# Six normalisations of a decoder: the squared channel halves are added on GpSimd, and TensorE makes one variance product per tile

### What is the reference?

```python
def _layernorm(x, axis=-1, eps=1e-05):
    m = jnp.mean(x, axis=axis, keepdims=True)
    v = jnp.var(x, axis=axis, keepdims=True)
    return (x - m) / jnp.sqrt(v + eps)

x = _layernorm(x + _L0_attn_ref(x, ...))
x = _layernorm(x + _L0_xattn_ref(x, ...))
x = _layernorm(x + _L0_ffn_ref(x, ...))
x = _layernorm(x + _L1_attn_ref(x, ...))
x = _layernorm(x + _L1_xattn_ref(x, ...))
x = _layernorm(x + _L1_ffn_ref(x, ...))
```

### What does the change do?

GpSimd also adds the two squared channel halves of each tile, for all eight tiles, into a new buffer of two tiles, and counts them in a new semaphore, both_done. TensorE makes one variance product per tile from that sum. ScalarE's wait before it writes the square buffer again is now for both_done. GpSimd's order is halves(1), halves(2), squares(0), halves(3), squares(1), and so on.

```diff
@@ -104,24 +104,38 @@
     st = Stage(nc, name)
     xsum = st.sb("x_sum", [P, 2, W])
     sq = st.sb("square", [P, 2, C, W])
+    sqsum = st.sb("square_sum", [P, 2, W])
     ln = st.sb("var_log", [P, 2, W])
     rs = st.sb("inverse", [P, 2, W])
     ps_mean = [st.ps(f"mean{k}") for k in range(3)]
     ps_var = [st.ps(f"var{k}") for k in range(3)]
     sum_done, mean_done, cen_done, sq_done, var_done = (
         st.sem(n) for n in ("sum_done", "mean_done", "cen_done", "sq_done", "var_done"))
+    both_done = st.sem("both_done")
     ln_done, rs_done, norm_done, stored = (st.sem(n) for n in ("ln_done", "rs_done", "norm_done", "stored"))
     x_here = [st.sem(f"x_here{t}") for t in range(NT)] if x_in is not None else None
     cols = [slice(t * W, (t + 1) * W) for t in range(NT)]
     with nc.Block() as block:
         @block.gpsimd
         def _(pool):
-            for t in range(1, NT):
+            def halves(t):
                 if t >= 3:
                     pool.wait_ge(mean_done, t - 1)
                 if x_in is not None:
                     pool.wait_ge(x_here[t], 16)
                 pool.tensor_tensor(xsum[:, t % 2, :], xf[:, 0, cols[t]], xf[:, 1, cols[t]], ALU.add).then_inc(sum_done, 1)
+
+            def squares(t):
+                pool.wait_ge(sq_done, t + 1)
+                if t >= 2:
+                    pool.wait_ge(var_done, t - 1)
+                pool.tensor_tensor(sqsum[:, t % 2, :], sq[:, t % 2, 0, :], sq[:, t % 2, 1, :], ALU.add).then_inc(both_done, 1)
+
+            halves(1)
+            for t in range(NT):
+                if t + 2 < NT:
+                    halves(t + 2)
+                squares(t)
 
         @block.tensor
         def _(pe):
@@ -139,12 +153,10 @@
                 mm.then_inc(mean_done, 1)
 
             def var(t):
-                pe.wait_ge(sq_done, t + 1)
+                pe.wait_ge(both_done, t + 1)
                 if t >= 3:
                     pe.wait_ge(ln_done, t - 2)
-                for c in range(C):
-                    mm = pe.matmul(ps_var[t % 3][:], mean_w[:], sq[:, t % 2, c, :], start=c == 0, stop=c == C - 1)
-                mm.then_inc(var_done, 1)
+                pe.matmul(ps_var[t % 3][:], mean_w[:], sqsum[:, t % 2, :], start=True, stop=True).then_inc(var_done, 1)
 
             for t in range(NT + 1):
                 if t < NT:
@@ -178,7 +190,7 @@
             def square(t):
                 act.wait_ge(cen_done, t + 1)
                 if t >= 2:
-                    act.wait_ge(var_done, t - 1)
+                    act.wait_ge(both_done, t - 1)
                 act.activation(sq[:, t % 2, :, :], xf[:, :, cols[t]], ACT.Square).then_inc(sq_done, 1)
 
             def inverse(t):
```

### What does the profiler show before the change?

One profiled execution on the slowest core, in us unless ns is written; L12 is line 12 of the kernel. 1 busy time (PEld: TensorE's weight loads), 2 busy tenths in 40 slices (PEclk: granted clock), 3 DMA queues, 4 the chain that ended last, 5 costly groups with the idle time before them and its releaser, 6 DMA issues. The chain is left out here.

```text
span 5136.5 us, 57288 instructions
## 1 busy us (share of the span) xinstructions
PE 4086.6 (80%) x16590; PEld 2408.7 (47%) x16606; DVE 2923.6 (57%) x6381; ACT 1995.4 (39%) x4207; POOL 735.0 (14%) x783
## 2 busy tenths in 40 slices
PE   5566656665665556779898989799988999999999
PEld 3344444443544433437575757333333444444443
DVE  4999999999999936947574747333342000000001
ACT  5444444444444225835353535455542111111112
POOL 1222322322322211011010100011110000000000
PEclk7666666666666568979897989899999999999999
DMA  0000000000000010010000000000002000000000
GB/s 19 6 8 9 7 8 9 7 8 9 7 7 7 7 43 26 0 33 1 1 1 1 1 1 0 21 0 0 0 0 90 0 0 0 0 0 0 0 0 33
DMA packets 41576, 47.69 MB, mean 9 GB/s; under 512 B 5791, under 2 KB 34001, under 8 KB 40352
## 3 DMA queue, kind: packets, MB, share of 16 engines
q1 hardware_dynamic: 39264, 44.31, 2.5%
q0 software_dynamic: 1024, 0.28, 0.2%
q10 hardware_dynamic: 1088, 0.84, 0.1%
HBM read 36.47 MB, written 8.39 MB: 9 GB/s over the span
## 5 line engine op out<-in xcount | busy, mean ns | idle before, releaser
L411 DVE SCALAR_TENSOR_TENSOR all_x<-ffn_bank,ffn_row_scales,all_x 128x512 f32 (+1 forms) x16 | 12.0, 750 | 972.7 <-PE ffn_bank L367 972.7
L346 PE MATMUL ffn_bank<-ffn_hidden_a,ffn_h 128*128 128x512 f32 x1024 | 440.8, 592 | 0.0
L358 PE MATMUL ffn_bank<-ffn_hidden_b,ffn_h 128*128 128x512 f32 x1024 | 440.8, 592 | 0.0
L2452 DVE TENSOR_TENSOR mesa_far_products<-mesa_far_products 128x128 f32<-128x128 f32 (+22 forms) x656 | 423.0, 645 | 3.5
L2444 DVE TENSOR_TENSOR mesa_far_products<-mesa_U 128x1760 f32<-128x1760 f32 (+3 forms) x224 | 403.6, 1802 | 0.0
L346 PEld LDWEIGHTS ffn_bank<-ffn_hidden_a,ffn_h 128*128 128x128 f32 x1024 | 194.6, 190 | 244.9 <-issue 243.0
L358 PEld LDWEIGHTS ffn_bank<-ffn_hidden_b,ffn_h 128*128 128x128 f32 x1024 | 194.6, 190 | 244.9 <-issue 244.9
L1583 DVE TENSOR_REDUCE nsa_top<-nsa_scores 128x4 f32<-128x256 f32 (+2 forms) x384 | 181.7, 528 | 210.4 <-PE nsa_scores L1302 210.4
L1882 PE MATMUL mesa_bank<-mesa_identity,mesa_k_beta 128*128 128x128 f32 x64 | 21.2, 435 | 327.7 <-ACT mesa_solution L2032 327.7
L1941 PE MATMUL mesa_bank<-mesa_identity,mesa_o_normed 128*128 128x128 f32 x64 | 22.0, 447 | 311.2 <-POOL mesa_o_normed L2271 311.2
L2271 POOL TENSOR_TENSOR mesa_weights<-mesa_weights,all_x 128x512 f32<-128x512 f32 x128 | 244.9, 1931 | 110.4 <-ACT mesa_weights L2082 110.1
(11 more groups left out here) (455 smaller groups left out, 8932.2 us busy)
## 6 DMA issues: line engine op xcount, KB each, us to landing
mesa_x_chunk<-in_x SPq DMA_DIRECT2D x32, 128.0 KB, 2.5
mesa_x_residual<-in_x SPq DMA_DIRECT2D x32, 128.0 KB, 2.5
x_out<-mesa_wo_out SPq DMA_DIRECT2D x32, 128.0 KB, 2.2
all_x<-x_out SPq DMA_DIRECT2D x8, 512.0 KB, 7.9
ffn_h<-in_h1T SPq DMA_DIRECT2D x1, 4096.0 KB, 15.8
ffn_h<-in_h2T SPq DMA_DIRECT2D x1, 4096.0 KB, 24.9
x_out<-all_x SPq DMA_DIRECT2D x8, 512.0 KB, 3.1
nsa_mask_float<-in_nsa_mask SPq DMA_DIRECT2D x8, 136.0 KB, 2.1
```

The lines of the kernel that those rows point to most:

```text
L346: mm = pe.matmul(ps[4 + m % 2][:], h1[:, c, m * P:(m + 1) * P], ha[:, c, :], start=c == 0, stop=c == CI - 1)
L358: mm = pe.matmul(ps[4 + m % 2][:], h2[:, c, m * P:(m + 1) * P], hb[:, c, :], start=c == 0, stop=c == CI - 1)
L2452: a = step(dve.tensor_tensor(far_p[:, 0:half * size, :], far_p[:, 0:half * size, :], far_p[:, (left - half) * size:left * size, :], ALU.add))
```

### What were the times without the change?

| | |
|---|---|
| time, median of 3 | 5141.13 us |
| the profiled execution's own time | 5138.61 us |
| its span in the trace | 5136.5 us |
| PE busy | 4086.6 us (80%) |
| DVE busy | 2923.6 us (57%) |
| ACT busy | 1995.4 us (39%) |
| POOL busy | 735.0 us (14%) |
| a variance pass, PE, in each normalisation | 592 ns median, 32 of them |
| a sum of halves, POOL, in the last one | 1278 ns median, 7 of them |

### What happened to the run time?

The edit cost 0.79% of the run time.

The kernel takes 5177.75 us (median of six runs, 5166.7 to 5185.69) against 5136.73 us for the kernel before (six runs): the ratio is 1.0079, 95% interval 1.0062 to 1.0097, or 41 us more. The profiled execution took 5171.91 us.

What follows compares the result with a forecast made beforehand. The loop over two tiles, previously binding together with TensorE, was to bind alone at about 5.7 us: +1.4 us in three turns, +1.0 at the start, 0.9 back at the end, +9 us in six normalisations: 5150 us, between 5138 and 5164.

Steps and rivals of the forecast that it cites:

- A time within 0.3% of the kernel before: Whole kernel: the outcome given the highest chance, 0.69, against 0.05 for faster and 0.26 for slower.
- the longer loop: Loop over two tiles through TensorE, VectorE, ScalarE, now GpSimd: grows by 0.47 us to about 5.7 us.
- the granted clock: TensorE's busy share falls to about half, clock too; loop products take twice as long, about 5180 us; slower: chance 0.26.
- neither binds: Per tile of 2.85 us, GpSimd's additions take 2.56 us and VectorE's operations 2.5 us, so neither sets the pace.
- The saving: On TensorE, two passes (0.86 us) leave the loop, giving it time to spare; last variance product 0.9 us sooner.

### Why was the prediction wrong?

The prediction said 5150 us, 9 us more; the kernel takes 5177.75 us, 41 us more. A time within 0.3% of the kernel before was held likeliest, and the loss is 0.79%.

**The main cause.** GpSimd is held while VectorE scales; of the three causes, beside the longer loop and the granted clock, it is the one whose removal gave most back. In the changed kernel three of the seven sums of halves in the last normalisation (two or three in the others) run beside VectorE's scaling, whose two operands both lie in SBUF, and take 2.25 to 2.31 us instead of 1.27. A sum that began at 5145.57, just behind a scaling that ran from 5145.52 to 5146.75, ended at 5147.88, 1.13 us after the scaling. With the inverse root in PSUM, so that the scaling reads only one operand from SBUF, the longest sum takes 1.29 us and the kernel is 24 us over the kernel before instead of 41 (ratio 1.0039, 1.0027 to 1.005): 17 of the 41 us. The same edit to the kernel before changes nothing (1.0002). Of the 17, some 13 are the hold itself: from the third variance product to the eighth each of the six normalisations takes 16.1 us with the holds and 13.9 without, at full clock in both. The other 4 came with the clock, which also stood higher without the holds, or are scatter; these runs don't part them. The Trainium skill, "SBUF — State Buffer", section "SBUF: two separate sides", states this rule: GpSimd and a VectorE operation with two SBUF inputs lock a shared pair of ports, "whichever ... starts first gets the pair for the whole instruction", and the other waits. The traces agree both ways: where GpSimd was first, the scaling took 2.30 us. They differ a little in the size: the held sum ended 1.13 us after the scaling, less than the 1.27 us that it takes alone.

**The step that failed: "GpSimd's two additions take 2.56 us of the new 2.85 us per tile ... so neither binds."** The prediction gave each addition 1.28 us and so kept GpSimd off the critical path. They take 1.27 and 2.25 us when one of them meets the scaling, and then GpSimd sets the pace: in the last normalisation variance products stood 3.50 and 3.44 us apart (5145.66, 5149.16, 5152.60) where 2.85 was forecast and 2.62 was measured before. The price of 1.28 us came from the kernel before, where GpSimd made one sum per tile, which ran before or beside the centring (it reads its mean from PSUM) and met a scaling with its last 0.2 us at most; the price was right and the neighbour changed. The profile page of the kernel before held a hint: GpSimd's products of two operands, of the same 128x512 shape, in the first attention (line 2271) averaged 1931 ns; what stretched them there was not tested.

**The granted clock was given as the strongest way to a loss, with about 5180 us.** TensorE's busy share would fall to half, the clock with it, and the products in the loop would take twice as long. The time came out near that number, but for the greater part for other reasons, and the nearness is luck. The clock did fall: in five normalisations it was 0.91 to 1.00 before and 0.79 to 0.90 after. But in the middle of the loop, where TensorE waited some 1.5 us before a variance product again and again, the products kept their 1.12 us; slow ones stood at the start of a normalisation (there in the kernel before too, in three of these five), around the first variance product and at the last one. In the last normalisation TensorE waited 2.89 us for the first sum of squares; the product behind it took 1.79 us instead of 1.12 and the passes that followed stood 0.85 us apart instead of 0.43, 1.2 GHz for 2.4. With two idle products put into that pause, in five of the six normalisations, the kernel was 33 us over the kernel before instead of 41, and with the inverse root in PSUM as well 14 instead of 24. So 8 to 10 us are the clock's in that pause; in both pairs the 95% intervals overlap, so the size is rough. All that the clock cost can be estimated from the five normalisations of the profiled executions: of their 31.9 us more, 11.0 are the holds (2.2 us each) and 9.0 the longer loop (1.8 us each, below), which leaves 11.9 for slower products. The clock then weighs about as much as the holds alone, and some 3.5 of it went with them: without the holds the five took 17.4 us more than before, 9.0 of them the loop. The Trainium skill, "TensorE: Matmul & The Clock Gate", section "HAM oscillation — how this bites in real kernels", describes TensorE's work that starts slow again behind a wait, there one for a transfer; the trace agrees for this wait on GpSimd, though not in every execution: with the inverse root in PSUM the product behind the same 2.89 us took 1.13 us.

**The longer loop was right in kind and nearly in size.** The loop runs from a variance product over the mean product, the centring and the square to the variance product two tiles on, and GpSimd's sum of squares now lies in it. The forecast was 5.7 us for two tiles, where it had been 5.24, and 1.5 us more per normalisation. With the inverse root in PSUM and the two idle products in the first pause, both, variance products stand 5.74 us apart (5.24 before), and a normalisation at full clock takes 29.1 us against 27.3. That 1.8 us, six times, is 11 of the 14 us by which this kernel is still over the kernel before; the 3 us left are within the interval, and what the clock has in them is open.

**The saving was worth nothing.** TensorE makes 34 passes in a normalisation instead of 50, 16 x 0.43 = 6.9 us less work at full clock. Before, TensorE and the loop set the pace together, so the engine that gained time only waited longer, and the slower clock took back most of its busy time (18.5 to 22.3 us for 34 passes, 22.5 to 25.2 for 50).

### What carries over to other kernels?

Before moving work to GpSimd, ask what VectorE runs beside it: price the addition from rows in which VectorE has two SBUF operands, not from rows in which one of them lies in PSUM, and consider moving one operand of the VectorE operation to PSUM. An operation taken from one engine and put on another inside a loop that closes over several engines is worth the difference of the two, not what the first engine saves. A pause that a change opens on TensorE can cost twice, as a wait and, as in most of the normalisations here, in the clock of the products behind it.

### What had not been expected of the hardware

- The hold goes both ways: a GpSimd addition of 1.27 us takes 2.31 beside a scaling that came first, and a scaling of 1.24 us takes 2.30 beside an addition that came first. With one operand in PSUM both ran at full speed together (1.21 and 1.28 us, begun 0.02 us apart).
- The same pause of TensorE does not always cost the clock: after 2.89 us the first variance product of the last normalisation took 1.79 us in the changed kernel and 1.13 us in the run with the inverse root in PSUM. Nor is it the length of the pause alone: in the run with the inverse root in PSUM the last variance product of the third normalisation took 2.08 us after 1.32 us, and that of the last one 1.13 us after the same 1.32. What decides it, the runs don't show.
